# Gathering the rows of the first two node blocks while the edges are still being sorted

**Profile.** The page is one execution under the profiler, slowest core; times in us unless marked ns, Lnnn a source line. Parts: engine busy times, 40 slices in busy tenths (PEclk is TensorE's granted clock), DMA queues, the critical chain, the costliest instruction groups (busy, mean ns, idle before and its releaser), DMA issues. The chain is left out here.

```text
span 1653.0 us, 24539 instructions
## 1 busy us (share of the span) xinstructions
PE 1322.7 (80%) x7509; PEld 1122.2 (68%) x7509; DVE 1117.2 (68%) x3189; ACT 902.3 (55%) x1789; POOL 897.5 (54%) x788
## 2 busy tenths in 40 slices
PE   3775799999999799999987999994554435999981
PEld 3664687888877688888876888883443324777760
DVE  7558466556566576767846877885787765677772
ACT  3760344333334576767664766643666663566663
POOL 5772667777774667878734243220333343356655
PEclk8887799999999899999998999996666667999995
DMA  2001888778777667677655665637888863255544
GB/s 65 3 2 34 297 277 278 246 256 264 262 234 260 218 224 252 236 256 264 238 189 164 212 220 186 218 112 237 330 331 329 321 270 79 61 110 131 132 99 106
DMA packets 133078, 330.64 MB, mean 200 GB/s; under 512 B 34420, under 2 KB 66828, under 8 KB 130132
## 3 DMA queue, kind: packets, MB, share of 16 engines
q1 hardware_dynamic: 80372, 185.94, 32.1%
q0 software_dynamic: 52576, 143.13, 28.7%
HBM read 166.39 MB, written 167.16 MB: 202 GB/s over the span
## 5 line engine op out<-in xcount | busy, mean ns | idle before, releaser
L1050 PE MATMUL ps_b<-yhi,whi 128*128 128x492 f32 (+1 forms) x960 | 398.1, 415 | 20.8 <-ACT aggT L942 16.3
L1050 PE MATMUL ps_b<-ylo,whi 128*128 128x492 f32 (+1 forms) x960 | 379.1, 395 | 0.0
L1050 PE MATMUL ps_b<-yhi,wlo 128*128 128x492 f32 (+1 forms) x960 | 379.0, 395 | 0.0
L942 ACT COPY aggT<-ps_b 128x492 f32<-128x492 f32 (+1 forms) x240 | 137.6, 574 | 314.2 <-PE ps_b L1050 314.0
L860 DVE BATCH_NORM_STATS2 stat<-aggT 128x6 f32<-128x492 f32 (+1 forms) x240 | 161.9, 677 | 151.4 <-ACT aggT L942 148.3
L702 POOL DMA_INDIRECT rows<-rows_out,node_at x160 | 185.7, 1161 | 110.6 <-ACT rows_out L948 64.7
L1050 PEld LDWEIGHTS ps_b<-yhi,whi 128*128 128x128 f32 x960 | 185.7, 193 | 52.1 <-ACT aggT L942 16.6
L1050 PEld LDWEIGHTS ps_b<-yhi,wlo 128*128 128x128 f32 x960 | 184.5, 192 | 38.5
L1050 PEld LDWEIGHTS ps_b<-ylo,whi 128*128 128x128 f32 x960 | 185.8, 193 | 30.3 <-issue 0.5
L1178 POOL DMA_INDIRECT out<-fin_out,node_at x80 | 79.4, 992 | 185.8 <-DVE fin_out L1247 97.2
L709 POOL TENSOR_TENSOR X<-X,own_row 128x1016 f32<-128x1016 f32 x40 | 96.3, 2410 | 131.6 <-ACT X L926 131.3
(11 more groups left out here) (407 smaller groups left out, 2941.9 us busy)
## 6 DMA issues: line engine op xcount, KB each, us to landing
z<-aggT SPq DMA_DIRECT2D x30, 1016.0 KB, 5.1
z<-aggT SPq DMA_DIRECT2D x30, 984.0 KB, 6.0
x_rows<-R SPq DMA_DIRECT2D x80, 256.0 KB, 3.9
fin_xr<-x_rows SPq DMA_DIRECT2D x20, 1024.0 KB, 9.3
X<-z SPq DMA_DIRECT2D x20, 1016.0 KB
X<-z SPq DMA_DIRECT2D x20, 984.0 KB
x<-fin_x SPq DMA_DIRECT2D x10, 1024.0 KB, 10.1
fin_X<-z SPq DMA_DIRECT2D x10, 1016.0 KB, 14.2
```

The lines of the kernel that those rows point to most:

```text
L942: nc.scalar.copy(f.aggT[t % 2][:, j, 0:cols(t)], f.ps_b[j % 2][:, 0:cols(t)]).then_inc(x["copied"], 1)
L1050: o = nc.tensor.matmul(f.ps_b[j % 2][:, 0:n], w[:, c, j * P:(j + 1) * P], y[g % 2][:, c, 0:n], start=(c == 0 and i == 0), stop=(c == C - 1 ...
```

**Timings so far.**

- time, median of 3 runs: 1652.86 us (1648.44 to 1658.84)
- the profiled execution: its own time / its span: 1654.69 us / 1653.0 us
- PE (TensorE matmul) busy: 1322.7 us, 80%
- DVE (VectorE) busy: 1117.2 us, 68%
- ACT (ScalarE) busy: 902.3 us, 55%
- POOL (GpSimd) busy: 897.5 us, 54%
- sort stage, from the start to the last VectorE instruction of it: 0 to 157.4 us
- graph layers, first VectorE instruction: 158.95 us
- mean granted TensorE clock: 0.889

**Reference program.**

```python
loops = jnp.arange(N)
src, dst = concat([edge_index[0], loops]), concat([edge_index[1], loops])
deg = segment_sum(ones, dst, N)
norm = rsqrt(deg)[src] * rsqrt(deg)[dst]
for l in range(3):
    h = x @ W[l].T
    agg = segment_sum(h[src] * norm[:, None], dst, N) + b[l]
    xn = (agg - mean(agg, 0)) * rsqrt(var(agg, 0) + 1e-5)
    x = relu(gamma[l] * xn + beta[l])
```

**Patch.** The two one-hot column arrays `hot_col` of the sort stage (each 128 x 40 x 80 bf16, 6400 bytes of a partition) no longer have memory of their own: they are views into the eight row buffers `R` (now allocated around both stages; array i lies in buffers 4i to 4i+3, 8192 bytes). At the end of GpSimd's part of the sort stage, after the last use of the one-hot columns and after the plain list has been loaded, GpSimd issues the gathers of the first eight tiles (the two plain blocks) into these buffers. The graph stage leaves these eight gathers out, and VectorE no longer clears the eight `R` buffers; GpSimd clears, early in the sort stage, the part of buffers 3 and 7 that the one-hot columns don't cover.

```diff
@@ -169,6 +169,7 @@
     srcs, ids, free, free_in, free_ps = (m.sem(f"ord_{n}") for n in ("srcs", "ids", "free", "free_in", "free_ps"))
     cols, colsT, colsT_out, rows_out = (m.sem(f"ord_{n}") for n in ("cols", "colsT", "colsT_out", "rows_out"))
     signs, signed, wt, whi, wlo = (m.sem(f"ord_{n}") for n in ("signs", "signed", "wt", "whi", "wlo"))
+    blank = m.sem("ord_blank")
     listed = [m.sem(f"ord_listed{i}") for i in range(4)]
     CH = 10
 
@@ -224,6 +225,8 @@
             nc.gpsimd.iota(s.nodef[:], [[P, NC]], base=0, channel_multiplier=1,
                            allow_small_or_imprecise_dtypes=True).then_inc(made, 1)
             nc.gpsimd.memset(s.minus[:], -1).then_inc(made, 1)
+            for i in range(2):
+                nc.gpsimd.memset(k.ring[:, 4 * i + 3, ET * NC // 2 - 3 * P * 4:], 0.0).then_inc(blank, 1)
             ge(pool, packed, 2)
             nc.gpsimd.affine_select(out=k.ident[:], in_=k.ident[:], compare_op=ALU.not_equal, fill=1.0,
                                     base=0, pattern=[[-1, P]], channel_multiplier=1).then_inc(made, 1)
@@ -262,6 +265,16 @@
             for r in range(4):
                 ge(pool, listed[r], 16 * (NC // 4))
             ge(pool, packed, 9)
+            for i in range(2):
+                ge(pool, looked[i], ET)
+                ge(pool, new_ps[i], ET - 1)
+            ge(pool, turned, 2 * G4)
+            ge(pool, blank, 2)
+            ge(pool, plain_in, 16)
+            for n in range(8):
+                i = m.tile(n // 4, n % 4)[0]
+                pool.indirect_dma_start(k.ring[:, n, :], None, a.x, bass.IndirectOffsetOnAxis(ap=k.node_at[:, i, 0:1], axis=0),
+                                        bounds_check=m.N - 1, oob_is_err=False).then_inc(k.r_in[n], 16)
 
         @block.vector
         def _(dve):
@@ -597,12 +610,12 @@
     g_in = [m.sem(f"gcn_g_in{i}") for i in range(4)]
     h_in = [m.sem(f"gcn_h_in{i}") for i in range(8)]
     z_got = [m.sem(f"gcn_z_got{i}") for i in range(3)]
-    r_in, r_out = ([m.sem(f"gcn_{n}{i}") for i in range(8)] for n in ("r_in", "r_out"))
+    r_in, r_out = k.r_in, [m.sem(f"gcn_r_out{i}") for i in range(8)]
     id_in = [m.sem(f"gcn_id_in{i}") for i in range(2)]
     kept = [m.sem(f"gcn_kept{i}") for i in range(2)]
     put = [m.sem(f"gcn_put{i}") for i in range(4)]
     sent = [m.sem(f"gcn_sent{i}") for i in range(2)]
-    m.counters += k.match_in + k.own_in
+    m.counters += k.match_in + k.own_in + k.r_in
 
     def runs(b):
         return 0 <= b < NB
@@ -687,10 +700,10 @@
 
             def own(b, j):
                 i, n = m.tile(b, j)[0], 4 * b + j
+                if n < 8:
+                    return
                 if m.edges(b):
                     pool.wait_ge(id_in[m.nth(b) % 2], 64 * (m.nth(b) // 2 + 1))
-                if n < 8:
-                    pool.wait_ge(x["zero"], n + 1)
                 ge(pool, x["turned"], n - 7)
                 ge(pool, r_out[n % 8], 16 * (n // 8))
                 pool.indirect_dma_start(f.R[n % 8][:], None, a.x, bass.IndirectOffsetOnAxis(ap=k.node_at[:, i, 0:1], axis=0),
@@ -882,7 +895,7 @@
                     nc.vector.tensor_tensor(k.wlo[0][:, q, :], f.ps_x[q % 2][:], k.whi[0][:, q, :].bitcast(F32),
                                             ALU.subtract).then_inc(x["wlo"], 1)
 
-            for spare in f.R + f.rows:
+            for spare in f.rows:
                 nc.vector.memset(spare[:], 0.0).then_inc(x["zero"], 1)
             nc.vector.memset(k.cont[:, 0, :], 0.0).then_inc(x["cont"], 1)
             v.link(nc.vector.memset(f.carry[0][:], 0.0))
@@ -1017,7 +1030,7 @@
                     act.wait_ge(x["wt"], q + 1)
                     nc.scalar.copy(k.whi[0][:, q, :], f.ps_x[q % 2][:]).then_inc(x["whi"], 1)
 
-            act.wait_ge(x["zero"], 12)
+            act.wait_ge(x["zero"], 4)
             for layer in range(L):
                 each_turn(body, layer)
 
@@ -1969,6 +1982,8 @@
             k.flag, k.srt, k.weight = (m.sb(n, [P, ET]) for n in ("flag", "srt", "weight"))
             k.srci, k.free_row, k.place_src = (m.sb(n, [P, ET], I32) for n in ("srci", "free_row", "place_src"))
             k.payload = m.sb("payload", [P, ET, width], I32)
+            k.ring = m.sb("R", [P, 8, d])
+            k.r_in = [nc.alloc_semaphore(name=f"rows_in{i}") for i in range(8)]
             with ExitStack() as part:
                 m.ctx = part
                 s = Bag()
@@ -1977,7 +1992,8 @@
                 k.identb = m.sb("identb", [P, P], BF16)
                 s.key, s.tmp, s.tmp2 = (two(n, [P, ET], I32) for n in ("key", "tmp", "tmp2"))
                 s.keyf, s.lof, s.colf, s.rank, s.pos, s.dinv = (two(n, [P, ET]) for n in ("keyf", "lof", "colf", "rank", "pos", "dinv"))
-                s.hot_col = two("hot_col", [P, ET, NC], BF16)
+                s.hot_col = [k.ring[:, 4 * i:4 * i + 4, :].rearrange("p r f -> p (r f)")[:, 0:ET * NC // 2].bitcast(BF16)
+                             .rearrange("p (t n) -> p t n", n=NC) for i in range(2)]
                 s.hot_lo = [m.sb("ord_hot_lo", [P, ET, P], BF16), k.cont]
                 s.hot_loT = [k.sel, m.sb("ord_hot_loT", [P, EPAD])]
                 s.hot_lane = s.hot_loT[1][:].rearrange("p (t n) -> p t n", n=P)
@@ -2020,7 +2036,7 @@
                 f.aggT = [m.sb(f"aggT{i}", [P, C, m.COLS]) for i in range(2)]
                 f.rows = [m.sb(f"rows_out{i}", [P, d]) for i in range(4)]
                 f.G = [m.sb(f"G{i}", [P, d]) for i in range(4)]
-                ring = m.sb("R", [P, 8, d])
+                ring = k.ring
                 f.R = [ring[:, i, :] for i in range(8)]
                 f.H = f.G + f.R[0:4]
                 f.diag, f.raw = f.R[3].rearrange("p (c n) -> p c n", c=C), ring[:, 4:8, :]
```

**Forecast.** A start-up chain at the seam of sort stage and layer 0 was taken to bound the kernel. First product 9 us earlier, edge-tile link 6 to 12 us won, in sum 9 to 10 us: 1643.5 us, range 1635 to 1651.

**Effect.** The kernel needs nearly the same time, 0.39% less.

| | before | after |
|---|---|---|
| time, median of 19 runs each | 1652.86 us (1648.44 to 1659.05) | 1646.15 us (1642.81 to 1650.56) |
| ratio after / before | | 0.9961, 95% interval 0.9949 to 0.9972 |
| span of the profiled execution | 1653.0 us | 1644.3 us |
| mean granted TensorE clock | 0.889 | 0.892 |

The interval stands for 4.6 to 8.4 us less. TensorE's busy time fell by 2.9 us (1322.7 to 1319.8), while the span of the two profiled executions differs by 8.7 us, so most of the difference lies in waiting.

A forecast was written before the change was run, and what follows sets the result against it.

The forecast's parts named there:

- 4.27 us of clearing: Before the graph stage's first gather: VectorE's clearing of row buffers, 4.27 us, moves off the path along with the eight gathers.
- The eight gathers fit into the sort stage: End of the sort stage: with the plain list loaded from 133.64, eight gathers of about 1.3 us fit before about 157.
- the sort stage should not get longer: End of the sort stage: its length stays the same, since its end hangs on VectorE and the Sync queue.
- The first product starts near 169.5: Start of layer 0: TensorE's first product starts near 169.5 instead of 178.42, a gain of 9 us.
- The link that sets the pace: First edge tile's gather, behind four place transfers: moves from 179.23 to 167 to 173, winning 6 to 12 us.
- The lead is kept: Layer 0 and beyond: the lead lasts, since TensorE is busy for 283.06 of 300 us from 200 to 500 us.
- The way to the other side: After the barrier: burst of stores and table loads delays places and edge gathers; with a slower sort stage, about 1657 us.

**Why the prediction was right, and which term was off.**

The forecast was 1643.5 us with a range of 1635 to 1651, and the kernel takes 1646.15.

**Main cause, forecast and shown.** The gain comes from the eight gathers that now run while GpSimd would idle before the barrier. With them put back into the graph stage and everything else of the change kept, the time was 1653.04 us, ratio 0.9997 to the kernel before (0.9984 to 1.0009). With the gathers early and as much clearing on VectorE as before, it was 1644.88 us, ratio 0.9955 (0.9940 to 0.9971). So the gathers are all of the gain that can be measured, and the clearing none. The forecast had put GpSimd's 27.89 us of idling before its first gather down to the clearing of a row buffer, and counted the 4.27 us of clearing as taken off the path. With the gathers put back and no clears of these buffers, GpSimd idled for 27.17 us all the same, and its first gather went out 0.66 us after VectorE's first instruction of the stage instead of 1.38. The clears had cost that gather 0.7 us, and the time none that can be measured.

**"The eight gathers fit into the sort stage" held, but with little room.** The load of the list, for which the first gather waits, began at 135.94 instead of 133.64, because the last scatters of the list ran to 134.74 instead of 132.44. The first gather went out at 139.26 and the last one ended at 151.86: 12.6 us for eight, where the forecast's 1.3 us each make 10.4. The estimate counted the gathers and not what GpSimd does behind them: before it joins the barrier it runs an instruction that the trace calls drain, and this ended at 159.1, 2.0 us after the other engines stood there. The graph stage began at 160.36 instead of 158.95 in the profiled execution. So "the sort stage should not get longer" failed there, by 1.41 us. It didn't fail in every execution: in two variants with all eight gathers early the drain ended at 158.4 and 157.8, before the last of the other engines. With only six gathers early it ended at 155.7, and VectorE's wait at the seam was back at 1.54 us.

**"The first product starts near 169.5" was hit, at 169.37, but partly by luck, and it wasn't worth 9 us.** The forecast gave the product 10.5 us from the old start of the stage (158.95): 8.38 us of TensorE at half clock and about 2 for a copy and a split. It took 9.01 us from a start that was 1.41 us later, with 6.45 us of TensorE at a granted clock of 0.65, so two errors of like size cancelled. The forecast named this as the first of two gains of like size. With the clearing put back on VectorE the first product started at 174.22, 4.85 us later, and the second product still at 179.19 instead of 179.20: the delay went into time in which TensorE would have waited for rows, 3.67 and 0.85 us in the kernel after.

**The link that sets the pace was forecast rightly.** It is the chain of place transfers (the small indirect DMAs that fetch an edge tile's node numbers), gather and turning of the first edge tile. Its gather went out at 172.33, inside the forecast's 167 to 173, and the turning moved from 185.98 to 175.96, or 10.0 us, inside the 6 to 12 that the forecast gave this link, with the later start of the stage already in it. The four places no longer take turns with gathers in GpSimd's queue; with the gathers put back there, it was 27.25 us again from the stage's first VectorE instruction to the turning of that tile, against 15.60.

**"The lead is kept" held within about 3 us.** In the profiled execution the second product took 1.37 us longer than in the kernel before, at a mean granted clock of 0.54 against 0.80. The clock had been 1.00 in the first product, and between the two TensorE worked for 2.39 of 6.87 us. 11.08 us won from the stage's start to the second product, less 1.41, less 1.37, make the lead of 8.30 us that the trace shows there; it was 6.6 at the end of layer 0 and 8.7 at the end of the span. The Trainium skill, "TensorE: Matmul & The Clock Gate", section "HAM oscillation — how this bites in real kernels", says that waits for DMA let the array's clock fall, so that the next piece of work starts cold; the trace agrees, with 0.54 behind the 3.67 us wait. That loss isn't in every execution: with six gathers early the second product ran at 1.00 behind a wait of 2.56 us.

**The way to the other side that was named came in part.** The forecast warned that the stores and tables, now sent in one burst, would delay the places and stall TensorE at a low clock. They did: the first edge gather waited 6.51 us for its places instead of 2.83, and TensorE 3.67 us for the rows. It stayed small against the 11.08 us won, and the forecast's 1657 us for this way weren't reached. Holding 2.5 MB of that burst back cut the wait for the places to 2.03 us and gave the waits for rows of the next link 4.41 us instead of 4.52, with a time of 1644.18 us, not clearly different: the bytes that were held back ran beside the next gathers, with the DMA engines busy for 0.99 of the time.

So the mechanism and its sign were right, and the size was short: 6.7 us, at most 8.4 by the interval, against 9.4. In the pair of profiled executions the lead was 10.0 us at the first edge tile and 8.30 after the second product, where the lower clock had taken 1.37 that the forecast's sum left out. With the clearing put back and with the stores held back, both with all eight gathers early, that lead was 10.3 and 9.1 us. Why the median gain is 6.7 us and not 8 or more isn't shown: the profiled pair ended 8.7 us apart, and single executions of one kernel spread over 8 to 11 us.

**What to carry to other kernels.**

Work that only waits for an engine's queue can be moved into that engine's idle time before a barrier, but its last issue has to come early enough: count what the engine does behind it, and leave the last pieces for after the barrier if they are needed late. Here six early gathers and two behind the barrier took 1642.09 us against 1646.15 for eight early ones, an edit that also changed the order of the transfers behind the barrier. Before adding up gains at the start of a pipeline, find the link that comes last: a first product that started 4.85 us later changed nothing, since TensorE had 4.52 us of waiting for the rows of the next tile behind it.

**What the hardware showed.**

- GpSimd's drain at the stage's end took 6597 ns in the kernel before, and exactly that also with the gathers put back, where GpSimd had waited for the landing of all its transfers first. Behind early gathers it ended 7.2 us after the last one's row ended (151.86 to 159.1), and 7.1 us with six (148.62 to 155.7). What it does in that time no run here shows. The Trainium skill, "Perfetto Trace Analysis", section "DMA Instruction — SWDGE (GPSIMD)", says that the row of such a DMA ends when its descriptors have been written, not when the data has moved; the trace agrees, with rows of about 1.06 us and 3.7 us from issue to landing.
- The clock fell back between two products of the same block: in the profile after, the first product ran at a granted clock of 1.00, and the second, which came after 3.67 and 0.85 us of waiting for rows, at 0.54. With the clearing put back, where TensorE waited for nothing between the two products, the second ran at 1.00.
